# Local attention stage: the norm and turning of x, and the first products of a batch, placed in the feed-forward part of the pass ahead

## The edit

In the second layer's feed-forward part, the residual XR is added to X before b2, the statistics of the next batch's x are taken (q = 0, ch = 3), XS is normed in place (q = 1, ch = 0 and 1), turned and copied to XTA (q = 1, ch = 1 to 4), and the first tile's q and k of the next batch are formed before the down projections, which then write XR. After the first attention x1 is XS plus the projection. Each pair of output tiles is stored by itself. Ahead of the loop, the first batch does its work in pairs of tiles, with loads split and put in another order. ScalarE gets an Exp of one column at the head of each pass. The loop over layers on GpSimd and on the DMA queue is written out. After the last batch, the work on a next batch is done on batch 0 again and not used.

The diff, cut to its core:

```diff
-                load_x(XS, 0, xs_loaded)
-                sp.wait_ge(xs_loaded.sem, xs_loaded.now(0, 0))
-                load_a(0)
-                sp.dma_start(turns[:], w["turns"]).then_inc(consts, 16)
+                def load_first(j):
+                    sp.dma_start(XS[:, 2 * j:2 * j + 2, :], scratch["x3"][2 * j * P:(2 * j + 2) * P, :].rearrange("(n p) d -> p n d", p=P)).then_inc(first_x[j], 16)
+
+                load_first(0)
+                sp.dma_start(gains[:], w["lgains"][0].partition_broadcast(P)).then_inc(first_gains, 16)
+                sp.dma_start(wqkv[:, :, 0:2 * INNER], w["wqkv"][0, :, :, 0:2 * INNER]).then_inc(first_w, 16)
+                sp.dma_start(turns[:, 0, :, :], w["turns"][:, 0, :, :]).then_inc(first_gains, 16)
+                for j in range(1, 4):
+                    load_first(j)
+                sp.dma_start(wqkv[:, :, 2 * INNER:3 * INNER], w["wqkv"][0, :, :, 2 * INNER:3 * INNER]).then_inc(a_loaded.sem, 16)
                 sp.dma_start(mask[:], w["lmask"]).then_inc(consts, 16)
+                sp.dma_start(turns[:, 1:N, :, :], w["turns"][:, 1:N, :, :]).then_inc(consts, 16)
+                sp.dma_start(wo[:], w["wo"][0]).then_inc(a_loaded.sem, 16)
+                sp.sem_inc(a_loaded.sem, 16)
+                sp.sem_inc(xs_loaded.sem, 16)
                 load_b(0)
                 with sp.Fori(0, BATCH) as b:
-                    sp.wait_ge(stored.sem, stored.prev(b, 0))
+                    sp.wait_ge(stored.sem, stored.prev(b, N // 2 - 1))
                     load_x(XR, b, xr_loaded)
-                    sp.wait_ge(xa_ready.sem, xa_ready.now(b, 3))
-                    load_x(XS, (b + 1) % BATCH, xs_loaded)
-                    with sp.Fori(0, DEPTH) as l:
+                    for l in range(DEPTH):
                         i = b * DEPTH + l
                         sp.wait_ge(y_done.sem, y_done.now(i, N - 1))
                         load_a((l + 1) % DEPTH)
-                        sp.wait_ge(w2_done.sem, w2_done.now(i, N - 1))
-                        load_b((l + 1) % DEPTH)
-                    sp.wait_ge(final.sem, final.now(b, 0))
-                    sp.dma_start(out[bass.ds(b * SEQ, SEQ), :].rearrange("(n p) d -> p n d", p=P), XR[:]).then_inc(stored.sem, 16)
-                sp.wait_ge(stored.sem, stored.now(BATCH - 1, 0))
+                        if l == 0:
+                            sp.wait_ge(x1_ready.sem, x1_ready.now(i, N - 1))
+                            load_x(XS, (b + 1) % BATCH, xs_loaded)
+                        for j in range(N // 2):
+                            if j == N // 4:
+                                sp.wait_ge(w2_done.sem, w2_done.now(i, N - 1))
+                                load_b((l + 1) % DEPTH)
+                            if l + 1 == DEPTH:
+                                sp.wait_ge(x2_ready.sem, x2_ready.now(i, j))
+                                sp.dma_start(out[bass.ds(b * SEQ + 2 * j * P, 2 * P), :].rearrange("(n p) d -> p n d", p=P),
+                                             XR[:, 2 * j:2 * j + 2, :]).then_inc(stored.sem, 16)
...
-                inverse_deviations(0)
-                with gp.Fori(0, BATCH * DEPTH) as i:
+                for j in range(4):
+                    pair = slice(2 * j, 2 * j + 2)
+                    gp.wait_ge(first_stats, j + 1)
+                    gp.tensor_tensor(rs[:, 0, pair], mv[:, pair, 1], eps[:, 0:2], ALU.add).then_inc(first_sums, 1)
+                    gp.wait_ge(first_sums, j + 1)
+                    gp.tensor_tensor(rs[:, 1, pair], rs[:, 0, pair], mhalf[:, 0:2], ALU.pow).then_inc(first_rstd, 1)
+                gp.sem_inc(pool_sum, 1)
+                gp.sem_inc(rs_ready.sem, 1)
...
+                def turn_xs(b, j):
+                    pe.wait_ge(xa_ready.sem, xa_ready.now(b, j))
+                    if j:
+                        pe.wait_ge(xa_kept.sem, xa_kept.now(b, j - 1))
+                    turn_pair(XS, 2 * j, xa_turned)
+
+                turn_xs(0, 0)
+                pe.wait_ge(first_w, 16)
+                pe.wait_ge(xa_kept.sem, xa_kept.now(0, 0))
+                for m in range(2):
+                    for k in range(DC):
+                        ins = pe.matmul(QK[:, m * 512:(m + 1) * 512], XTA[:, k, 0:P], wqkv[:, k, m * INNER:(m + 1) * INNER], start=(k == 0), stop=(k == DC - 1))
+                ins.then_inc(qk_done.sem, 1)
+                for j in range(1, 4):
+                    turn_xs(0, j)
                 with pe.Fori(0, BATCH) as b:
-                    def first_x(j):
-                        pe.wait_ge(xa_ready.sem, xa_ready.now(b, j))
-                        if j > 1:
-                            pe.wait_ge(xta_ready.sem, xta_ready.now(b, j - 2))
-                        else:
-                            pe.wait_ge(xta_ready.sem, xta_ready.prev(b, 11))
-                        turn_pair((VB, OB)[j % 2], 2 * j)
-
-                    first_x(0)
-                    first_x(1)
...
+                        at(a_loaded, 2)
                         if l == 0:
-                            at(a_loaded, 2)
-                            pe.wait_ge(xta_ready.sem, xta_ready.now(b, 0))
-                            query_key(0, 0)
-                            query_key(0, 1)
-                            first_x(2)
-                            first_x(3)
-                        pe.wait_ge(xta_ready.sem, xta_ready.now(b, 4 * l + 3))
+                            pe.wait_ge(xa_kept.sem, xa_kept.now(b, 3))
+                        else:
+                            pe.wait_ge(x2_kept.sem, x2_kept.now(b, 3))
                         values(0)
+                        if l == 0:
+                            pe.wait_ge(x2_ready.sem, x2_ready.prev(i, N // 2 - 1))
...
-                                if ch in (1, 3) and q:
+                                if ch in (1, 3) and q and l == 0:
                                     turn_x2(2 * q - 2 + ch // 2)
-                            if q == NG - 1 and l + 1 < DEPTH:
+                                if 0 < ch < 5 and q + 1 == NG and l + 1 == DEPTH:
+                                    turn_xs(b + 1, ch - 1)
+                            if q == NG - 1:
                                 at(u_ready, NG * HC - 2)
-                                pe.wait_ge(xta_ready.sem, xta_ready.now(b, 4 * l + 4))
+                                if l == 0:
+                                    pe.wait_ge(x2_kept.sem, x2_kept.now(b, 0))
+                                else:
+                                    pe.wait_ge(xa_kept.sem, xa_kept.now(b + 1, 0))
...
-                                if q == NG - 1 and s == 2:
+                                if q == NG - 1 and s == 2 and l == 0:
                                     turn_x2(2 * NG - 2)
-                        turn_x2(2 * NG - 1)
+                        if l == 0:
+                            turn_x2(2 * NG - 1)
...
+                def keep_xs(b, j):
+                    a.wait_ge(xa_turned.sem, xa_turned.now(b, j))
+                    keep_turned(XTA, 2, 2 * j, xa_kept.sem)
+
+                a.activation(warmed[:], ident[:, 0:1], ACT.Exp)
+                keep_xs(0, 0)
+                a.wait_ge(qk_done.sem, qk_done.now(0, 0))
+                a.activation(SQ[:].rearrange("p m n -> p (m n)"), QK[:], ACT.Square).then_inc(sq_done.sem, 1)
+                for j in range(1, 4):
+                    keep_xs(0, j)
...
+                        a.activation(warmed[:], ident[:, 0:1], ACT.Exp)
                         keep_v(0)
                         keep_qk(0)
...
+                                    keep_xs(b + 1, ch - 1)
+                        at_pass[0] = i + 1
+                        squares(0)
+                        at_pass[0] = i
+                        if l == 0:
+                            keep_x2(2 * NG - 2)
+                            keep_x2(2 * NG - 1)
...
+                def norm_pair(j):
+                    for n in (2 * j, 2 * j + 1):
+                        ins = v.tensor_scalar(XS[:, n, :], XS[:, n, :], mv[:, n, 0:1], rs[:, 1, n:n + 1], ALU.subtract, ALU.mult)
+                    ins.then_inc(xa_ready.sem, 1)
+
+                def first_pair(j):
+                    v.wait_ge(first_x[j], 16)
+                    for n in (2 * j, 2 * j + 1):
+                        ins = v.bn_stats(st[:, n, :], XS[:, n, :])
+                    ins.then_inc(first_statted, 1)
+                    v.wait_ge(first_statted, j + 1)
+                    for n in (2 * j, 2 * j + 1):
+                        ins = v.bn_aggr(mv[:, n, :], st[:, n, :])
+                    ins.then_inc(first_stats, 1)
+                    v.wait_ge(first_rstd, j + 1)
+                    norm_pair(j)
...
+                first_pair(0)
+                v.sem_inc(statted, 1)
+                v.sem_inc(stats.sem, 1)
+                v.wait_ge(first_gains, 32)
+                v.tensor_tensor(RT[:, 0, :, :], turns[:, 0, :, :], gains[:], ALU.mult).then_inc(first_turns, 1)
+                first_pair(1)
```

(156 more changed lines are left out.)

3 lines of the change are left out of this document (removed).

## The program it belongs to

```python
def _layer(x, wqkv, qs, ksc, wo, lg, lb, w1, b1, w2, b2):
    b, n, _ = x.shape
    h = shift_token(x)            # second half of the features from the token before
    q, k, v = jnp.split(h @ wqkv, 3, axis=-1)      # 8 heads of 64
    q = l2norm(to_heads(q)) * qs
    k = l2norm(to_heads(k)) * ksc
    q, k = rotary_xpos(q, k)
    o = local_attention(q, k, v)  # windows of 128, own window and the one before, softmax
    x = x + o.transpose(0, 2, 1, 3).reshape(b, n, INNER) @ wo
    h = shift_token(x)
    mu = h.mean(-1, keepdims=True)
    var = h.var(-1, keepdims=True)
    h = (h - mu) / jnp.sqrt(var + 1e-05) * lg + lb
    a, g = jnp.split(h @ w1 + b1, 2, axis=-1)
    return x + (a * jax.nn.gelu(g, approximate=False)) @ w2 + b2
...
x = x + _L1_ffn_ref(_layernorm(x, axis=-1), ...)   # both layers run on the normed x; the sum is with x
```

## Where the time went without the edit

| what | value |
|---|---|
| time, median of 3 runs | 3304.92 us (3302.53 to 3306.62) |
| time of the profiled execution | 3305.09 us |
| its span in the profile | 3303.3 us |
| TensorE busy (share of the span) | 3040.3 us (92%) |
| VectorE busy | 1814.2 us (55%) |
| ScalarE busy | 1537.6 us (47%) |
| mean granted TensorE clock | 0.966 |
| local stage: first load issued | at 1597.41 us |
| L2626, final add of a batch (DVE) | 2.29 us |
| L2446, 8 norms of x (DVE) | 2.67 us together |
| L2425, statistics of 8 tiles of x (DVE) | 2.71 us together |
| load of a batch of x, 1024 KB | 7.7 us from issue to landing (median of 5) |
| store of a batch of the output, 1024 KB | 11.8 us from issue to landing (median of 4) |

### Its profile

One profiled execution on the slowest core, in us unless ns is written; L12 is line 12 of the kernel. 1 busy time (PEld: TensorE's weight loads), 2 busy tenths in 40 slices (PEclk: granted clock), 3 DMA queues, 4 the chain that ended last, 5 costly groups with the idle time before them and its releaser, 6 DMA issues.

```text
span 3303.3 us, 54306 instructions
## 1 busy us (share of the span) xinstructions
PE 3040.3 (92%) x18544; PEld 1976.4 (60%) x18545; DVE 1814.2 (55%) x4863; ACT 1537.6 (47%) x4141; POOL 640.2 (19%) x768
## 2 busy tenths in 40 slices
PE   8979999988999979999599998999989999899998
PEld 4557777765666646666365654655646556556564
DVE  5556666652222257777574654756537456375563
ACT  5546666641111135555364552644626446264461
POOL 5511211120000033331130210302103022031220
PEclk9989999998999989999799999999999999999999
DMA  4382322311000021110300002000020000200001
GB/s 130 121 262 58 96 91 61 119 40 29 24 23 22 13 58 35 34 39 15 114 1 28 28 28 67 1 28 28 20 74 1 28 28 1 84 11 28 28 1 67
DMA packets 120902, 162.10 MB, mean 49 GB/s; under 512 B 22707, under 2 KB 108955, under 8 KB 116157
## 3 DMA queue, kind: packets, MB, share of 16 engines
q1 hardware_dynamic: 115836, 140.20, 13.7%
q0 software_dynamic: 4800, 18.49, 1.6%
HBM read 103.95 MB, written 54.71 MB: 48 GB/s over the span
## 4 chain that ended last, share of the span: by engine, by line
PE 24%; DVE 15%; issue 10%; ACT 2%; DMA 1%; DVEq 0%; SPq 0%
PE s_QK L2188 5%; PE s_T L2198 5%; PE s_SC L2188 5%; DVE s_SBE L2501 4%; DVE s_ss L2466 2%; DVE s_RQ L2484 2%; PE s_QK L2071 2%; DVE s_M L2471 2%; DVE s_M L2475 2%; PE s_T L2149 1%; PE s_OB L2166 1%; PE s_SC L2105 1%; PE s_OB L2136 1%; PE s_VB L2083 1%; PE s_VB L2044 1%
## 5 line engine op out<-in xcount | busy, mean ns | idle before, releaser
L2501 DVE CUSTOM_DVE_ANT_0 s_SBE<-s_SC,s_mask,s_rn 128x256 f32<-128x256 f32 x512 | 216.5, 476 | 255.5 <-issue 241.8
L2326 ACT ACTIVATE s_SBE<-s_SBE,s_nm 128x256 f32<-128x256 f32 x512 | 255.2, 504 | 51.9 <-DVE s_nm L2501 51.7
L1676 ACT ACTIVATE s_E<-s_SC,s_mn 128x154 f32<-128x154 f32 x512 | 194.0, 391 | 163.7 <-DVE s_mn L1722 163.7
L2071 PE MATMUL s_QK<-s_wqkv,s_XTA 128*128 128x512 f32 x512 | 257.8, 631 | 7.9 <-ACT s_XTA L2291 7.1
L1246 PE MATMUL s_A<-gate_up,s_XT 128*128 x560 | 254.5, 597 | 2.8 <-ACT s_XT L1299 2.8
L2014 POOL TENSOR_TENSOR s_rn<-s_ssm,s_mhalf 128x16 f32<-128x16 f32 x64 | 185.5, 2899 | 366.9 <-DVE s_ssm L2467 366.9
L2021 POOL TENSOR_TENSOR s_RD<-s_rden,s_ones 128x256 f32<-128x256 f32 x128 | 116.8, 913 | 568.4 <-DVE s_rden L2508 568.4
L943 ACT ACTIVATE s_E<-s_E,s_pm 128x1178 f32<-128x1178 f32 x128 | 162.4, 1270 | 45.9 <-DVE s_pm L1069 45.9
L1305 ACT ACTIVATE s_SG<-s_A 128x512 f32<-128x512 f32 x70 | 41.8, 597 | 296.2 <-PE s_A L1246 296.1
L838 PE MATMUL s_T<-ident,s_E 128*128 128x128 f32 (+1 forms) x1280 | 178.3, 278 | 1.4 <-ACT s_E L943 1.1
L2121 PE MATMUL s_T<-ident,s_SBE 128*128 128x128 f32 x1024 | 143.0, 286 | 36.8 <-ACT s_SBE L2326 36.8
(11 more groups left out here) (319 smaller groups left out, 6554.9 us busy)
## 6 DMA issues: line engine op xcount, KB each, us to landing
scratch_regions<-s_zero SPq DMA_DIRECT2D x32, 516.0 KB, 5.7
s_wqkv<-in_wqkv SPq DMA_DIRECT2D x9, 1536.0 KB, 6.5
s_w<-in_w SPq DMA_DIRECT2D x9, 1368.0 KB
s_X<-in_x SPq DMA_DIRECT2D x64, 128.0 KB, 2.6
gate_up<-in_gate_up SPq DMA_DIRECT2D x8, 1024.0 KB, 19.2
scratch_x<-s_X SPq DMA_DIRECT2D x64, 128.0 KB, 2.1
s_w<-in_w SPq DMA_DIRECT2D x9, 684.0 KB
s_XS<-scratch_x SPq DMA_DIRECT2D x5, 1024.0 KB, 7.7
```

The lines of the kernel that those rows point to most:

```text
L1676: a.activation(E[:, g % 2, k, i * NCTX:(i + 1) * NCTX], SC[g % 2][:, k, i * NCTX:(i + 1) * NCTX], ACT.Exp, scale=-1.0, bias=mn[:, g % 2, 2 ...
L2071: ins = pe.matmul(QK[:, m * 512:(m + 1) * 512], XTA[:, k, n * P:(n + 1) * P], wqkv[:, k, m * INNER:(m + 1) * INNER], start=(k == 0), stop= ...
L2326: ins = a.activation(E[:, g % 2, h, :], SM[:, g % 2, h, :], ACT.Exp, scale=-1.0, bias=nm[:, g, h:h + 1], accum_out=den[:, g, h:h + 1])
L2501: ins = v.tensor_tensor_reduce(SM[:, g % 2, h, :], SC[:, h % 2 * 512 + h // 2 * 2 * P:h % 2 * 512 + (h // 2 + 1) * 2 * P], mask[:, min(n, ...
```

## A guess before measuring

No engine was taken as full; batch boundaries lose the time. Boundaries -36, VectorE's added work +4, start -9 and end +1 sum to -40 us: 3265 us predicted, range 3250 to 3283 us.

## Measured

The kernel now needs 1.5% less time.

The changed kernel takes 3253.93 us (median of 4 runs, 3251.46 to 3256.52) against 3305.36 us before (median of 4, 3302.53 to 3306.62). The ratio is 0.9846, with a 95% interval of 0.9829 to 0.9863: 51 us faster. The forecast was 3265 us with a range of 3250 to 3283 us, so the time lies in the range and the direction is the forecast one, but the gain of 40 us that was forecast is 11 us too small.

A forecast was written before the change was run, and what follows sets the result against it.

The forecast's parts named there:

- The main cause: Batch boundaries: final add, loop's turn, norm, turning, first products and first tile in sequence cost 21.5 us more than inside a batch.
- The gain at a boundary: From last down projections to steady tile: 70.1 us becomes about 55, less 3.4 of first products; 12 us saved, three times.
- The turn: At each batch boundary: the loop's turn, 6.2 us with nothing issued, stays behind the down matmuls and last add.
- The values product: At each batch boundary: starts after down matmuls, last add and loop's turn, with 43.8 us from its start to the steady tile.
- The clock: At each batch boundary: some 1.5 us for a clock that fell during the loop's turn.
- the first products: In the feed-forward part, ahead of the down projections: TensorE's only new work, 3.4 us.
- VectorE's added work: Second layer's feed-forward part: 8 us more of residual add, statistics and norm, falling into gaps; charged 1 us per batch, 4 in all.
- the way to a slower kernel that was named: VectorE's 8 us and the first tile's 5 us per batch delay feed-forward matmuls, 52 us: 3322 us; slower given 0.03.
- The start: Start of the stage: loads in order of need, first K tile scaled at about 1624 instead of 1632.76, 9 us earlier.
- The end: After the last batch: unused first products cost 3.4 us, storing in four pieces gives back about 2.4; 1 us lost.

## Looking back

### Why the prediction was right, and where a term was off

**The main cause was forecast, and holds.** The kernel lost time where one batch ends and the next begins, because final add, norm, turning, first products and first tile followed one another there while TensorE waited. The change moved them into the feed-forward part. That is 48 of the 54 us between the two traces: the time from batch to batch fell from 419.5 to 403.4 us, three times. With all of it put back behind the down projections, and only the new start, the Exp ahead of each pass and the place of the loop's turn kept, the kernel took 3290.06 us, so 36 of the 51 us were gone again. With the first products alone put back it took 3272.86 us; with norm and turning put back as well, 3270.07 us; with the residual alone put back, 3269.18 us. Of the pieces, then, the products and the residual carry the gain. With the products behind, it makes nearly no difference where norm and turning stand: a batch took 411.8 us with them behind as well and 411.6 us without. No run moved them alone.

**The gain at a boundary was put at 12 us and was 16.0 us.** The step that was off is the sum of what stays between the start of the last 12 down matmuls and the steady tile, the first attention tile from which the chain of waits repeats itself. It was put at 2.6 us for these matmuls, 0.7 for the last add, 6.2 for the loop's turn (each engine goes back to the head of the loop over the batches), then the values product and the 43.8 us that follow its start between layers, and 1.5 for the clock, or 54.8 us, where 70 us stood before. It was 50.7 us at the first boundary and 49.1 and 49.0 us at the other two. Three terms were wrong:

- The turn was read as 6.2 us from a line "issue" in the chain of waits. The timeline of the kernel before has the final add in that stretch, and the idle time after it is 4.3 us (start us, us, engine, line, operation, idle before):

```profile
2030.96 2.29 DVE L2626 TENSOR_TENSOR s_XR<-s_X,s_XR 128x2048 f32<-128x2048 f32 x1 [0.92 <-PE s_VB L2044]
...
2037.57 2.67 DVE L2446 TENSOR_SCALAR s_X<-s_XS,s_mv,s_rs 128x256 f32<-128x256 f32 x8 [4.31 <-issue]
```

  In the kernel after, last add and turn together take 4.5 us, from 2025.60 to 2030.09, where 6.9 were charged: 2.4 us less.
- The values product was put after the turn, as if all engines turned together. The timeline of the kernel after shows otherwise (last down matmuls, values product, scaling of the first K tile):

```profile
2015.04 10.53 PE L2240 MATMUL s_T<-s_w,s_SBE 114*128 114x256 f32 x48
...
2025.40 1.88 PE L2125 MATMUL s_VB<-s_wqkv,s_XTA 128*128 128x512 f32 x4
...
2030.09 0.69 DVE L2518 TENSOR_TENSOR s_RQ<-s_RQ,s_rn 128x512 f32<-128x512 f32 x1 [3.79 <-issue]
```

  TensorE goes from the last down matmul to the values product without a gap; only VectorE's turn is on the path, and behind it the scaling of the first K tile (0.7 us) in place of the values product (2.0 us). From that scaling to the steady tile it is 43.6 us, where 45.3 were charged: 1.7 us less. The two terms make the 4.1 us of the first boundary.
- The clock was charged at each boundary. At the first, TensorE restarted at a granted clock of 0.66, and the first four matmuls and the scores took 4.4 us, against 2.8 at the two others, where it was 1.00. So the 1.5 us charged were about right (1.65) at one boundary of three.

  With the first K tile scaled before VectorE's turn, nothing waits for that turn. The kernel then took 3239.08 us, 15 us less than the changed one, and a batch 399.9 us, 3.6 us less: the turn was what remained on the path.

Of the 20.4 us by which this stretch became shorter on average, 4.3 are paid in the feed-forward part: 3.4 for the first products, as forecast, 0.4 for one more turning before the last down matmuls, and 0.5 that the traces do not place. The list of what stood at a boundary before also lacked a term: ScalarE's wait of 2.52, 2.55 and 2.09 us between its first two copies of the turned x, right after the loop's turn. It went with the rest: with everything put back behind, but the loop turned only after it, that wait is gone, and a batch took 416.8 us, 2.7 us less than before the change.

**VectorE's added work was charged with 4 us and cost next to nothing.** The feed-forward chunks of the second layer keep their pace although the residual add, the statistics and the norm now lie among them (in batch 0 at 1965.8, 1972.7 and from 1993.6 us). The chain of waits of the kernel after:

```profile
1956.52 3.43 PE s_SC L2230 x8
...
1989.42 3.44 PE s_QK L2230 x8
...
2011.77 3.43 PE s_QK L2113 x8
```

From the first of these starts, a chunk of the first group of tiles, to the first chunk of the second group it is 32.90 us, and from there to the end of the second group's chunks 22.35 us. The same stretches before:

```profile
1964.13 3.43 PE s_SC L2188 x8
...
1997.04 3.44 PE s_QK L2188 x8
...
2018.51 7.77 PE s_T L2198 x36
```

They are 32.91 and 21.47 us. The 0.88 us more of the second stretch are TensorE's own, four turnings of 0.44 us in place of two. So the way to a slower kernel that was named, by which VectorE's work would hold up the matmuls, did not come about; at most the 0.5 us per batch left over above could be its share.

**The start was put at 9 us and gave 6.4 us.** The first K tile was forecast to be scaled at about 1624 us and was, at 1624.26, 8.5 us sooner than before. But 1.6 us of that are luck, since the stage itself began so much sooner, behind code that was not touched; counted from the first load it is 6.9 us. VectorE now does the norm of the last two pairs of tiles before that scaling, one after the other, and the chain of waits goes from the norm of the last pair through its turning to the values product, which starts at 1623.46 and takes 3.78 us, twice the 1.88 us of later tiles. **The end was put at 1 us lost and lost 2.1 us**: the unused first products and one more turning cost 3.9 us, and from the last down matmuls to the end it is 1.7 us less with the residual added earlier and four stores.

### What to carry to other kernels

Where a loop's last work and the next pass's first work form one chain over several engines, move the whole chain into a stretch that one engine bounds and the others have gaps in; half of it can be worth nothing: with the products behind, it made 0.2 us per batch whether norm and turning were moved or not. Then look at what each engine has queued when the loop turns: here TensorE, with 10.5 us of matmuls still to do, turned without a gap, and VectorE, which had run dry, set the restart 3.8 us later. Giving VectorE its next small task (0.7 us) before the turn gained 3.6 us per batch. A line "issue" in a chain of waits isn't an overhead to be carried over until the timeline shows that no instruction of that engine is running in it.

### What the runs showed of the hardware that was not expected

A turn of the loop cost VectorE about 4 us when it had nothing left to do: its idle time there was 4.31, 4.39 and 4.10 us at the three boundaries before, and 3.79, 3.82 and 3.71 us after the change. With everything put back behind, in the loop of the changed kernel, it was 4.54, 3.92 and 5.40 us. The Trainium skill, Advanced Engine Details and Errata, Control Flow Timing, gives about 51 ns for a branch-always and about 108 ns for a compare-and-branch. The 3.8 us of the traces here are some 75 and 35 times as long, so by these figures the branch is a small part of the turn. What the rest is no run here separates.

TensorE shows no idle time at the same turn when 48 down matmuls (10.5 us) stand before it. With everything behind, only four transposes stand right before it, and the timeline of that run has the values product at

```profile
2037.30 3.78 PE L2125 MATMUL s_VB<-s_wqkv,s_XTA 128*128 128x512 f32 x4 [3.69 <-issue]
```

so TensorE was idle for 3.69 us, 3.0 us of them after ScalarE's last copy for it had ended (at 2034.30). The Trainium skill, Advanced Engine Details and Errata, Sequencer Loop, says that the sequencer reads on and queues instructions for its engine; both rows agree with that. Whether the number of queued instructions decides it was not tried.
